# Gated cross-attention and FP8 feed-forward block: the order in which weights and activations are loaded at the start

## Chip, cores and metric

The kernel runs on one core of one Trainium2 chip. The metric is the device time of one execution in microseconds (us).

## The reference

There are eight batch rows of 256 tokens with 1024 features. For each row:

```
q   = layernorm(x)
sim = ctx @ q^T / sqrt(256), softmax over the context positions
x   = x + tanh(g_xattn) * (sim^T-weighted sum of ctx)
n   = layernorm(x)
h   = silu(fq(n) @ gate^T) * (fq(n) @ up^T)      # inner size 2752
x   = x + tanh(g_ffn) * (fq(h) @ down^T)
```

`fq` divides by a scale, clips to 448 and rounds to FP8 (e4m3) and back. The weights hold FP8 values stored as f32.

## The kernel before

The weights stay in SBUF as bf16 for the whole kernel: `w_gate` and `w_up` in 11 "pairs" of 256 inner columns (the last one, the tail, has 192), and `w_down` in 22 blocks of 128. They arrive once, by GpSimd's DMA queue, which reads f32 from HBM and writes bf16. Everything else (`x`, the transposed `xT`, the context `ctx_sb` and the transposed context `ctxT`) is loaded per batch row by SyncE's (SP's) queue, into single buffers for `xT`, `ctxT` and `ctx_sb` and two for `x`.

A batch row has two parts. The attention part: statistics and centring of `xT` on VectorE (L558), scores on TensorE (L368, from `xT` and `ctxT`), softmax, the attention products (L385, from `ctx_sb`), a second norm, the rounding to FP8 and the transposes of it (L396). The feed-forward part: for each of 11 pairs the gate product and the up product (both L410; the last pair has L415 and L417 too), then the down products (L432), four groups of 22 matmuls. The attention of row b+1 is woven by hand into the feed-forward of row b. Only row 0's attention stands alone at the start, with dummy matmuls (L375) in its gaps that keep TensorE busy.

TensorE's program has these waits on weights: pair p's gate product waits for both halves of pair p (`s_wgu[p]`), the first down matmul for `s_wd[0]` (blocks 0 to 10) and the twelfth for `s_wd[1]` (blocks 11 to 21). `w_down` is the scratch of row 0's rounding, so its load waits for `s_q` (all four quantised pieces of row 0).

SP issues at the start x, xT, ctxT (two halves with a semaphore each), ctx of row 0 and x of row 1, then xT and ctxT of row 1 when row 0's scores are done, and ctx of row 1 when its attention is done. Then a loop of three passes with two rows each calls `row`, which issues the loads for row b+2 and the stores of row b. GpSimd issues pairs 0 and 1 right away, computes two inverse roots for row 0's norm, then issues pairs 2 to 7, two more roots, the rest of the pairs and the down weights.

Of the kernel before, what the change touches and what calls it, by code (L numbers as in the profile page):

```python
# [21 lines left out]
BATCH, SEQ, DIM, INNER = 8, 256, 1024, 2752  # L22
TT = SEQ // P
# [15 lines left out]
def gated_xattn_ffn(nc, x, x_t, ctx, ctx_t, scalars, gate_main, gate_tail, up_main, up_tail,  # L39
# [5 lines left out]
    with es:  # L45
# [6 lines left out]
        def sem(name):  # L52
            return es.enter_context(nc.semaphore(name))
# [52 lines left out]
        s_ctxt = [sem(f"ctxT_loaded{h}") for h in range(2)]  # L106
        s_wgu = [sem(f"gate_up_weights{p}") for p in range(PAIRS)]
        s_wd = [sem(f"down_weights{h}") for h in range(2)]
# [49 lines left out]
        @block.sync  # L158
        def _(sp):
            sp.dma_start(sc[:, :], scalars.to_broadcast([P, 8])).then_inc(s_scal, 16)  # L160

            def load_x(a, t, odd):
                sp.dma_start(xs[odd][:, t, :], x[bass.ds(a, 1), t * P:(t + 1) * P, :].rearrange("o p n -> p (o n)"))\
                    .then_inc(s_x[odd][t], 16)

            def load_xt(a):
                sp.dma_start(xT[:, :, :], x_t[bass.ds(a, 1), :, :, :].rearrange("o p k n -> p (o k) n"))\
                    .then_inc(s_xt, 16)

            def load_ctxt(a):  # L170
                for h in range(2):
                    ks = slice(4 * h, 4 * h + 4)
                    sp.dma_start(ctxT[:, ks, :], ctx_t[bass.ds(a, 1), :, ks, :].rearrange("o p k n -> p (o k) n"))\
                        .then_inc(s_ctxt[h], 16)

            def load_ctx(a):
                sp.dma_start(ctx_sb[:, :, :], ctx[bass.ds(a, 1), :, :].rearrange("o (t p) n -> p (o t) n", p=P))\
                    .then_inc(s_ctx, 16)

            def store(b, t, odd):  # L180
                sp.wait_ge(s_out, NG * b + HALVES * (t + 1))
                sp.dma_start(out[bass.ds(b, 1), t * P:(t + 1) * P, :].rearrange("o p n -> p (o n)"), xs[odd][:, t, :])\
                    .then_inc(s_store[t], 16)

            def store_half(b, g, odd):
                t, h = divmod(g, HALVES)
                sp.wait_ge(s_out, NG * b + g + 1)
                sp.dma_start(out[b, t * P:(t + 1) * P, h * 512:(h + 1) * 512], xs[odd][:, t, h * 512:(h + 1) * 512])\
                    .then_inc(s_store[t], 16)

            def row(b, odd, following):
                if following:
                    sp.wait_ge(s_score, TT * b + 2 * TT)
                    load_ctxt(b + 2)
                    sp.wait_ge(s_att, NG * b + 2 * NG)
                    load_ctx(b + 2)
                for t in range(TT):
                    store(b, t, odd)
                    if following and t == 0:
                        sp.wait_ge(s_q, NJ * b + 2 * NJ)  # L200
                        load_xt(b + 2)
                    if following:
                        sp.wait_ge(s_store[t], 16 * b + 16)
                        load_x(b + 2, t, odd)

            for t in range(TT):
                load_x(0, t, 0)
            load_xt(0)
            load_ctxt(0)
            load_ctx(0)  # L210
            for t in range(TT):
                load_x(1, t, 1)
            sp.wait_ge(s_score, TT)
            load_xt(1)
            load_ctxt(1)
            sp.wait_ge(s_att, NG)
            load_ctx(1)
            with sp.Fori(0, BATCH - 3, 2) as b:
                row(b, 0, True)
                row(b + 1, 1, True)  # L220
            row(BATCH - 2, 0, False)
            for g in range(NG):
                store_half(BATCH - 1, g, 1)
            for t in range(TT):
                sp.wait_ge(s_store[t], 16 * (BATCH - 1 + HALVES))

        @block.gpsimd
        def _(pool):
            pool.memset(w_down[DTAIL:P, KI - 1, :], 0.0).then_inc(s_pad, 1)
            pool.wait_ge(s_pad, 1)  # L230
            pool.memset(nhalf[:, :], -0.5).then_inc(s_const, 1)
            pool.memset(ident[:, :], 0.0).then_inc(s_ident, 1)
            pool.memset(ident_b[:, :], 0.0).then_inc(s_ident, 1)
            pool.wait_ge(s_const, 1)
            pool.wait_ge(s_ident, 2)
            for m in (ident, ident_b):
                pool.affine_select(out=m[:, :], in_=m[:, :], compare_op=ALU.not_equal, fill=1.0,
                                   base=0, pattern=[[-1, P]], channel_multiplier=1).then_inc(s_const, 1)

            def inverse_root(n, t):  # L240
                pool.wait_ge(s_var, n + 1)
                pool.tensor_tensor(rstd[:, t:t + 1], veps[:, t:t + 1], nhalf[:, t:t + 1], ALU.pow)\  # L242
                    .then_inc(s_rstd, 1)

            def load_pair(p):
                pool.dma_start(w_gate[:, p, :, :], gate_main[:, p, :, :]).then_inc(s_wgu[p], 16)
                pool.dma_start(w_up[:, p, :, :], up_main[:, p, :, :]).then_inc(s_wgu[p], 16)


            load_pair(0)  # L250
            load_pair(1)
            for t in range(TT):
                inverse_root(t, t)
            for p in range(2, FULL - 2):
                load_pair(p)
            for t in range(TT):
                inverse_root(TT + t, t)
            for p in range(FULL - 2, FULL):
                load_pair(p)
            pool.dma_start(w_gate[:, FULL, :, 0:TAIL], gate_tail).then_inc(s_wgu[FULL], 16)  # L260
            pool.dma_start(w_up[:, FULL, :, 0:TAIL], up_tail).then_inc(s_wgu[FULL], 16)
            half = KI // 2
            pool.wait_ge(s_q, NJ)
            pool.dma_start(w_down[:, 0:half, :], down_main[:, 0:half, :]).then_inc(s_wd[0], 16)
            pool.dma_start(w_down[:, half:KI - 1, :], down_main[:, half:KI - 1, :]).then_inc(s_wd[1], 16)
            pool.dma_start(w_down[0:DTAIL, KI - 1, :], down_tail).then_inc(s_wd[1], 16)
            with pool.Fori(1, BATCH) as a:
                for n in range(2 * TT):
                    inverse_root(2 * TT * a + n, n % TT)
# [558 lines left out]
```

## Time and profile before

| | |
|---|---|
| median of 3 runs | 631.51 us (631.0 to 631.93) |
| profiled execution, first to last instruction | 629.7 us; its own device time was not recorded apart, the median lies 1.8 us above the span |
| busy: TensorE, VectorE, ScalarE, GpSimd | 607.2, 482.2, 197.9, 37.9 us |
| mean granted TensorE clock | 0.989 of full speed |
| moved by DMA | 59.17 MB written by the queues, 67.38 MB read from HBM |

The times of the profile are microseconds from the first instruction. Row 0's feed-forward begins at 47.14 us. "PEclk" is the TensorE clock that was granted, as a share of full speed (2.4 GHz); "DMA share" is the mean busy share of 16 DMA engines, which can exceed 1 when packets overlap; GB/s counts written bytes.

### The profile page before, as it was taken

The page shows a single profiled execution, that of the slowest core. Times are in us where ns is not written, and L with a number is a line of the kernel's source. Part 1 is how long each engine was busy: PE and PEld are TensorE (multiplying, and loading weights), DVE is VectorE, ACT ScalarE, POOL GpSimd, SP SyncE. Part 2 cuts the span into 40 slices and gives each one's busy share as a digit, 9 for nine tenths or more (in the row PEclk, how much of TensorE's full clock was granted, in tenths as well). Part 3 has the DMA queues.
Part 4 walks back from the last instruction along what each step waited for, and adds up shares of the span by engine and source line. Part 5 has one row for each costly group of instructions (what it writes and reads, how often), then busy time and mean ns, then how long its engine had stood idle before and what let it go on. Part 6 is the DMA issues. An engine that isn't in the chain of part 4 may idle for free.

```text
span 629.7 us, 11308 instructions
## 1 busy us (share of the span) xinstructions
PE 607.2 (96%) x4478; PEld 444.2 (71%) x4478; DVE 482.2 (77%) x1045; ACT 197.9 (31%) x241; POOL 37.9 (6%) x67
## 2 busy tenths in 40 slices
PE   4999995999999999999999999999999999999997
PEld 4688874478674877568684786658775686848863
DVE  4297789457897868968699678978689687995771
ACT  0073324222144233332244222441343322442210
POOL 7032000000000100000000000001000000000000
PEclk9899999899999999999999999999999999999999
DMA  8999999040302222050220412031120500000001
GB/s 250 280 288 237 232 240 220 36 168 21 114 1 97 104 67 67 0 184 16 67 67 33 167 56 77 0 133 67 67 67 0 200 0 0 0 33 35 2 1 68
DMA packets 16023, 59.17 MB, mean 94 GB/s; under 512 B 3648, under 2 KB 3648, under 8 KB 14720
## 3 DMA queue, kind: packets, MB, share of 16 engines
q1 hardware_dynamic: 10672, 41.95, 18.3%
q0 software_dynamic: 5328, 16.91, 13.5%
q8 instruction: 15, 0.25, 0.2%
q14 instruction: 8, 0.07, 0.0%
HBM read 67.38 MB, written 8.39 MB: 120 GB/s over the span
## 4 chain that ended last, share of the span: by engine, by line
PE 93%; DVE 2%; DMA 2%; another core or an unknown queue 1%; ACT 0%; issue 0%; SPq 0%; POOL 0%
PE ps_down L432 25%; PE ps_up L410 23%; PE ps_gate L410 23%; PE ps_misc L368 9%; PE ps_misc L385 8%; PE ps_misc L396 2%; DMA ctxT<-ctx_t 2%; PE ps_gate L415 1%; DVE stats L528 0%; DVE x_row L586 0%; PE ps_down L375 0%; PE ps_misc L357 0%; ACT w_down L288 0%; DVE w_down L660 0%
## 5 line engine op out<-in xcount | busy, mean ns | idle before, releaser
L432 PE MATMUL ps_down<-w_down,hq 128*128 128x512 bf16 x704 | 158.8, 383 | 8.1 <-DMA w_down<-down_tail 7.8
L410 PE MATMUL ps_up<-qT,w_up 128*128 128x256 bf16 x1344 | 161.0, 273 | 1.1 <-ACT qT L296 1.1
L410 PE MATMUL ps_gate<-qT,w_gate 128*128 128x256 bf16 x1344 | 161.1, 273 | 0.0
L410 PEld LDWEIGHTS ps_up<-qT,w_up 128*128 128x128 bf16 x1344 | 130.8, 98 | 22.5 <-issue 5.6
L410 PEld LDWEIGHTS ps_gate<-qT,w_gate 128*128 128x128 bf16 x1344 | 131.1, 98 | 19.0 <-issue 4.2
L432 PEld LDWEIGHTS ps_down<-w_down,hq 128*128 128x128 bf16 x704 | 68.0, 99 | 90.3 <-DMA w_down<-down_tail 8.3
L305 ACT ACTIVATE act_sb<-ps_gate,fac 128x512 f32<-128x512 f32 x80 | 54.7, 685 | 206.3 <-DVE hq L647 148.9
L606 DVE SCALAR_TENSOR_TENSOR act_sb<-ps_up,fac,act_sb 128x512 f32<-128x512 f32 x80 | 59.9, 749 | 34.3 <-PE ps_up L410 28.6
L368 PE MATMUL ps_misc<-ctxT,xT 128*128 128x256 f32 x256 | 59.3, 391 | 4.3 <-DMA ctxT<-ctx_t 4.2
L632 DVE SCALAR_TENSOR_TENSOR act_sb<-hmag,act_sb 128x512 f32<-128x512 bf16 x88 | 60.5, 687 | 1.1
L642 DVE SCALAR_TENSOR_TENSOR hq<-hmag,act_sb 128x512 bf16<-128x512 bf16 x88 | 59.9, 681 | 0.0
L385 PE MATMUL ps_misc<-ctx_sb,qrow 128*128 128x512 f32 x128 | 57.5, 593 | 0.9 <-DVE qrow L578 0.9
L368 PEld LDWEIGHTS ps_misc<-ctxT,xT 128*128 128x128 f32 x256 | 49.4, 196 | 12.0 <-issue 5.1
L680 DVE SCALAR_TENSOR_TENSOR x_row<-ps_down,fac,x_row 128x512 f32<-128x512 f32 x32 | 24.0, 749 | 44.2 <-PE ps_down L432 44.0
L242 POOL TENSOR_TENSOR rstd<-veps,nhalf 128x1 f32<-128x1 f32 x32 | 21.7, 678 | 488.7 <-DVE veps L534 488.7
L288 ACT ACTIVATE zmag<-x_row,nm2r,rs2r 128x1024 bf16<-128x1024 f32 x28 | 34.7, 1238 | 51.6 <-DVE qrow L673 51.2
L296 ACT ACTIVATE qT<-ps_misc 128x1024 bf16<-128x1024 bf16 x32 | 31.7, 1015 | 56.5 <-PE ps_misc L396 56.5
L528 DVE BATCH_NORM_STATS2 stats<-x_row 128x6 f32<-128x512 f32 x64 | 41.1, 684 | 8.7 <-DMA x_row<-x 8.1
L385 PEld LDWEIGHTS ps_misc<-ctx_sb,qrow 128*128 128x128 f32 x128 | 23.1, 190 | 24.6 <-issue 23.4
L621 DVE TENSOR_SCALAR hmag<-act_sb 128x512 uint16<-128x512 uint16 x88 | 37.0, 420 | 0.3
L667 DVE SCALAR_TENSOR_TENSOR qrow<-zmag,xT 128x1024 bf16<-128x1024 bf16 x28 | 34.2, 1220 | 0.8 <-PE ps_misc L396 0.6
L290 ACT ACTIVATE xT<-x_row,nm,rs 128x1024 f32<-128x1024 f32 x28 | 34.3, 1226 | 0.0
(66 smaller groups left out, 395.5 us busy)
## 6 DMA issues: line engine op xcount, KB each, us to landing
x_row<-x SPq DMA_DIRECT2D x16, 512.0 KB, 5.2
xT<-x_t SPq DMA_DIRECT2D x8, 1024.0 KB, 4.8
ctxT<-ctx_t SPq DMA_DIRECT2D x16, 512.0 KB, 4.8
ctx_sb<-ctx SPq DMA_DIRECT2D x8, 1024.0 KB, 4.9
out<-x_row SPq DMA_DIRECT2D x14, 512.0 KB, 2.7
w_gate<-gate_main POOLq DMA_DIRECT2D x10, 512.0 KB, 32.2
w_up<-up_main POOLq DMA_DIRECT2D x10, 512.0 KB, 34.5
w_down<-down_main POOLq DMA_DIRECT2D x1, 2816.0 KB, 46.3
```

What stands on the lines that cost most here:

```text
L288: act.activation(zmag_slot(a, j), xs[odd][:, t, :], ACT.Identity, bias=nm2r[:, t, w:w + 1], scale=rs2r[:, t, w:w + 1]).then_inc(s_zmag, 1)
L290: act.activation(z_slot(a, j), xs[odd][:, t, :], ACT.Identity, bias=nm2[:, t, w:w + 1], scale=rs2[:, t, w:w + 1]).then_inc(s_z, 1)
L305: act.activation(act_sb[:, p % 2, :], ps_gate[p % 2][:, :], ACT.Silu, scale=fac[:, 2:3]).then_inc(s_silu, 1)
L368: m = pe.matmul(ps_misc[t][:, 0:SEQ], xT[:, k, t * P:(t + 1) * P], ctxT[:, k, :], start=(k == 0), stop=(k == KD - 1))
L385: m = pe.matmul(ps_misc[(g + 1) % 2][:, :], probs[:, t, c * P:(c + 1) * P], ctx_sb[:, t, h * 512:(h + 1) * 512], start=(t == 0), stop=(t = ...
L410: m = pe.matmul(bank[p % 2][:, i * SEQ:(i + 1) * SEQ], wt[:, p, k, i * P:(i + 1) * P], qT[:, w, k, :], start=(k == 0), stop=(k == KD - 1))
L432: m = pe.matmul(ps_down[g % 2][:, :], hq[:, k, t * P:(t + 1) * P], w_down[:, k, h * 512:(h + 1) * 512], start=(k == 0), stop=(k == KI - 1))
L528: return mark(dve.bn_stats(stats[:, t, h, :], xs[odd][:, t, h * 512:(h + 1) * 512]))
L606: dve.scalar_tensor_tensor(out=v, in0=ps_up[p % 2][:, :], scalar=fac[:, 3:4], in1=v, op0=ALU.mult, op1=ALU.mult).then_inc(s_h, 1)
L621: at["exponent"] = mark(dve.tensor_scalar(hmag[:, p % 2, :].bitcast(u16), high, 0x7F80, 0x0040, ALU.bitwise_and, ALU.bitwise_or))
L632: at["sum"] = mark(dve.scalar_tensor_tensor(out=v, in0=hmag[:, p % 2, :], scalar=ROUND, in1=v, op0=ALU.mult, op1=ALU.add))
L642: at["rounded"] = mark(dve.scalar_tensor_tensor(out=hq_pair(p), in0=hmag[:, p % 2, :], scalar=-ROUND, in1=act_sb[:, p % 2, :], op0=ALU.mul ...
```

## The change

SP waits for the whole second half of the down weights before it issues row 2's transposed context (once, in the call of `row` for b = 0); what SP issues after it stands behind this wait. For that, SP's loop is written out, so that b is a number. GpSimd computes row 0's first two inverse roots first, then waits until both halves of row 0's transposed context have landed, and issues pairs 0 and 1 and the rest only then.

```diff
             def row(b, odd, following):
                 if following:
                     sp.wait_ge(s_score, TT * b + 2 * TT)
+                    if isinstance(b, int) and b == 0:
+                        sp.wait_ge(s_wd[1], 32)
                     load_ctxt(b + 2)
                     sp.wait_ge(s_att, NG * b + 2 * NG)
                     load_ctx(b + 2)
@@
-            with sp.Fori(0, BATCH - 3, 2) as b:
-                row(b, 0, True)
-                row(b + 1, 1, True)
+            for b in range(BATCH - 2):
+                row(b, b % 2, True)
@@
+            for t in range(TT):
+                inverse_root(t, t)
+            for h in range(2):
+                pool.wait_ge(s_ctxt[h], 16)
             load_pair(0)
             load_pair(1)
-            for t in range(TT):
-                inverse_root(t, t)
             for p in range(2, FULL - 2):
                 load_pair(p)
```

## Rows read from the trace of the kernel before

**Rows 1.** The page: busy time of each engine; DMA share in 40 slices of 15.7 us.
```profile
PE 607.2 (96%) x4478; PEld 444.2 (71%) x4478; DVE 482.2 (77%) x1045; ACT 197.9 (31%) x241; POOL 37.9 (6%) x67
...
DMA  8999999040302222050220412031120500000001
```

**Rows 2.** Waits of TensorE, whole span: us in total, times, longest.
```profile
PE ps_down L432 <- DMA w_down<-down_tail: 7.8, 1, 7.8
PE ps_misc L368 <- DMA ctxT<-ctx_t: 4.2, 1, 4.2
```

**Rows 3.** The page: software (GpSimd's) queue, HBM bytes, issues of two activation arrays.
```profile
q0 software_dynamic: 5328, 16.91, 13.5%
HBM read 67.38 MB, written 8.39 MB: 120 GB/s over the span
...
ctxT<-ctx_t SPq DMA_DIRECT2D x16, 512.0 KB, 4.8
ctx_sb<-ctx SPq DMA_DIRECT2D x8, 1024.0 KB, 4.9
```

**Rows 4.** Stages: window, its length, busy us by engine, PEclk, DMA share, GB/s.
```profile
3.00:4.00 1.00, 0.96 (x10) 0.96 (x11) 0.25 (x3) 0.20 (x1) 0.96 (x2) 1.00 0.70 222
7.00:8.00 1.00, 0.90 (x17) 0.72 (x13) 1.00 (x4) 0.00 (x0) 0.57 (x1) 1.00 1.13 397
8.00:9.00 1.00, 0.00 (x0) 0.00 (x0) 0.93 (x4) 0.00 (x0) 0.00 (x0) 1.00 1.01 291
19.00:20.00 1.00, 1.00 (x3) 0.82 (x4) 0.00 (x0) 0.00 (x0) 0.00 (x0) 0.50 1.07 299
60.00:72.00 12.00, 12.00 (x82) 10.57 (x81) 9.62 (x24) 3.31 (x5) 1.12 (x1) 1.00 1.06 213
96.00:112.00 16.00, 8.16 (x68) 5.52 (x66) 14.63 (x29) 6.12 (x8) 0.00 (x0) 0.90 0.83 198
115.00:116.00 1.00, 1.00 (x5) 0.41 (x4) 0.00 (x0) 0.00 (x0) 0.00 (x0) 0.71 0.00 0
```

**Rows 5.** Timeline from the start to row 0's products: start, us, what, idle before.
```profile
3.04 0.70 POOL L246 DMA_DIRECT2D w_gate<-gate_main  x1
...
9.48 1.28 PE L375 MATMUL ps_down<-ident_b 128*128 128x128 bf16 x20
10.53 2.48 DVE L558 TENSOR_TENSOR xT<-xT,ps_misc 128x512 f32<-128x512 f32 x4 [0.73 <-DMA xT<-x_t]
...
14.97 9.84 PE L368 MATMUL ps_misc<-ctxT,xT 128*128 128x256 f32 x32 [4.21 <-DMA ctxT<-ctx_t]
...
26.80 7.13 PE L385 MATMUL ps_misc<-ctx_sb,qrow 128*128 128x512 f32 x16 [0.87 <-DVE qrow L578]
...
47.14 1.91 PE L410 MATMUL ps_gate<-qT,w_gate 128*128 128x256 bf16 x16
...
63.52 1.91 PE L410 MATMUL ps_gate<-qT,w_gate 128*128 128x256 bf16 x16
...
86.26 0.38 SPq L177 DMA_DIRECT2D ctx_sb<-ctx  x1
```

**Rows 6.** Timeline of TensorE around row 0's down products.
```profile
101.14 2.54 PE L432 MATMUL ps_down<-w_down,hq 128*128 128x512 bf16 x11
111.52 9.28 PE L432 MATMUL ps_down<-w_down,hq 128*128 128x512 bf16 x33 [7.84 <-DMA w_down<-down_tail]
...
121.53 4.91 PE L432 MATMUL ps_down<-w_down,hq 128*128 128x512 bf16 x22
```

**Rows 7.** Issues L247 at 0 to 20 us (two rows), L177 at 80 to 100.
```profile
L247 POOL DMA_DIRECT2D w_up<-up_main x8: 536/564/616, 3.7 to 15.3; - x8
DMA to landing us min/median/max: 13.0/33.7/50.4
...
DMA to landing us min/median/max: 25.0/25.0/25.0
```

**Rows 8.** The chain that ended last: row 2's scores (start, us).
```profile
148.02 6.91 PE ps_misc L368 x32
```

## The prediction

> **What bounds the kernel now.** The page's share of busy time comes first, and it nearly ends the search: TensorE is busy for 96% of the span [rows 1]. So a gain has to come out of the few microseconds in which it isn't. The waits of TensorE are the second view. It lists seven, each counted once, together 18.7 us, and two of them are long: 7.8 us for the down weights and 4.2 us for the first transposed context [rows 2]. A wait that happens once in eight rows lies in row 0 or before it, so the change has to be read there.
>
> The third view is the traffic. The page's queues and issue sizes give the bytes [rows 3]. The weights land as 16.91 MB of bf16, but they are read as f32, since the HBM read of 67.38 MB is twice 16.91 plus 33.55 MB of activations. So they weigh 33.8 MB on the read side. A row's four activation arrays are 1024 KB each, 4.19 MB together. The stages tell the rate [rows 4]. At 7 to 8 us the queues write 397 GB/s, and at 60 to 72 us, where there are weights alone, 213 GB/s written, which is 426 GB/s read; in both the DMA share is about 1. The engines are full and the unit to count in is bytes read.
>
> Now the account until the down weights are in. It holds rows 0 and 1 (8.39 MB), the transposed context and context of row 2 (2.10 MB) and all the weights (33.8 MB), 44.3 MB. The flow begins at about 3.3 us (222 GB/s in the slice from 3 to 4 us) and the waiting matmul starts at 111.52 us [rows 4, 6]. 44.3 MB in 108.2 us is 0.410 MB/us. The first sixth of the kernel is one long transfer, and TensorE catches up with it at the down products: 11 matmuls at 101.14 us, then nothing until 111.52 [rows 6]. After that no wait of TensorE is on the list, so what comes out of this stall comes off the end of the kernel.
>
> **Part 1, the third row's loads behind the down weights.** SP now waits for both semaphore counts of the second down half before it issues the transposed context of row 2, and the context stands behind that. In the trace of before, the context was issued at 86.26 us and took 25.0 us to land, so until 111.3 us, together with the down weights [rows 5, 7]. All 2.10 MB therefore went through before the stall ended. At 0.410 MB/us they cost 5.12 us. Bounds: at the 0.426 of the pure weight stretch 4.9 us. From below, the engines are not all full at the end, with a share of 0.83 over 96 to 112 us, so 2.7 us of their time was already empty [rows 4]; if the slowest engine gains nothing from what the others drop, 2.4 us is left. I take 5.1, since the slices of the page have the DMA engines at 8 or 9 tenths from the start to 110 us [rows 1].
> What stands behind the new wait on SP: row 2's context, the stores of row 0, and then xT and x of row 2. The stores wait for the down products anyway. The transposed context of row 2 would be issued at about 107 us and has 2 MB to share the queues with; even at 25 us it is in by 132. It is wanted at 148.02 less the gain, about 143 [rows 8]. The cover is some 11 us at worst, and without cover each late microsecond would cost one.
>
> **Part 2, the weights behind the first transposed context.** Before, the weights were issued at 3.04 us [rows 5]. The written rate falls from 397 to 291 GB/s at 8 us, with the share at 1 [rows 4]; this is where packets that are read as f32 and written as bf16 enter. So there are 5.0 us from the issue to the flow. Until then the activations had the engines, afterwards they shared them, and the first half of the transposed context came only at 14.97 us.
> After, activations alone flow. 0.22 MB are in by 4 us; x and xT (2.10 MB), plus half of the transposed context make 2.62 MB, in at 4 + 2.40/0.41 = 9.9 us, and the second half at 11.1. The scores then wait for the warm-up matmuls, which end at 10.76, and for the first centring, which began at 10.53 us before [rows 5]. VectorE had waited 0.73 us for xT there, so it begins at 9.8 and has the first of its four pieces (2.48/4) done at 10.4. The scores start at 10.8 instead of 14.97, 4.2 us earlier. TensorE does not go idle, so it keeps its full clock. Before, it had idled 4.21 us and the granted clock was 0.50 (1.2 GHz) still at 19 to 20 us [rows 4, 5]; the scores took 9.84 us with it, and the same 32 matmuls of row 2 took 6.91 [rows 5, 8]. That is 2.9 more, 7.1 us together. The attention starts at 19.7 instead of 26.80, row 0's gate products at 40.0 instead of 47.14. Its context of 1.05 MB is in at 11.1 + 2.6 = 13.7 us, or 16.3 if it has to share, so it is covered.
> Does the later start starve row 0? The cruellest order puts all 8.39 MB of rows 0 and 1 ahead of the weights. Pair p, 2.10 MB read, is then in at 3.3 + (8.39 + 2.10(p+1))/0.41. As a test in before: pair 7 comes out at 64.7, and its last half was issued at 15.3 us and landed 50.4 later, at 65.7 [rows 7]. Pair 4 has the least room: in at 49.4, wanted at 63.52 - 7.1 = 56.4 [rows 5]. So 7 us of cover. GpSimd's 16 issues at 0.70 us or less end by 23 us, while the next inverse root is wanted only in the second half of the attention; the two roots moved ahead cost nothing, since they wait for the same statistics.
> What is new is a hole. The weights are issued at about 11.5 us and flow at 11.5 + 5.0 = 16.5. The activations issued at the start, 5.24 MB, last until 4 + 5.02/0.41 = 16.2. A hole of 0.3 us, at most 1.2 if the landing of the transposed context is told late. I take 0.4. It is a loss of one for one, as the engines are the bound.
> The Trainium skill (DMA: Bandwidth & Descriptors, Specifications) gives about 1 us to the first byte on the GpSimd path. By that there would be no hole and the sum would be 0.4 us better; this trace has 5.0, from the drop in the written rate, and it decides.
>
> **Where the 7.1 us go.** TensorE reaches the down products at 101.14 - 7.1 = 94.0. The first down half is in 5.51 MB / 0.41 = 13.4 us ahead of the last byte, so at 93.4; the 11 matmuls end at 96.6. The last byte is in at 111.5 - 5.1 + 0.4 = 106.8. The stall grows from 7.8 to 10.2 us and eats the whole gain of the head. What counts is 4.7 us.
>
> **Clock after the stall.** Before, the 33 matmuls after the stall took 9.28 us against 4.91 for 22 at full clock, so 7.4 for 33 and 1.9 us lost; the clock came back within 115 to 116 us [rows 4, 6]. After the longer stall it is down as well. After the first idle time it was still down 5.0 us after the restart, after this one it came back after some 4 (0.71 over the slice from 115 us). A low stretch costs half its length. So I take the same 1.9 us, with 0 as the bound below and 2.5 or a little over above.
>
> **Part 3, SP's program written out.** SP drops its loop and register arithmetic; no transfer moves in order. SP spends its time waiting for results. Zero, hidden by TensorE's work of every later row; 0.3 us either way as a bound, at the start or end of the program.
>
> **Sum.** -5.1 + 0.4 + 0 = -4.7 us. On the profiled execution, 629.7 us of span becomes 625.0. The median of the runs shown is 1.8 us above that span, and with the same surroundings it becomes 626.8.
>
> **Rivals.**
> *The activations were riding for nothing.* If row 2's 2.10 MB only filled empty engine time, the down weights keep their time: 631.5 + 0.4 = 631.9, no change. For it: the share of 0.83 at the end. Against it: the context landed with the last weights, so both stood in one line. The Trainium skill (the same page, Queues, rings and completion order) says that each engine goes round its queues packet by packet; by this rule the weights pay for each foreign packet, and the 25.0 us agree. Chance 0.06.
> *The hole is larger.* The weights find idle engines for 3 to 5 us, since the issue itself is slow: 629.5 to 631. Against it: the activations queued at the start cover until 16. Chance 0.05.
> *Slower: the weight queue keeps its own pace.* If it takes no more when the activations are gone, the delay of its start from 3.04 to about 11.5 us is passed on in full, 8.5 - 5.1 = +3.4, 634.9 us. It decides for slower from a hole of 5.1 us. Against it: alone it reads 426 GB/s, all that the engines give. Chance 0.05.
> *Larger gain.* The clock returns sooner after the stall, or the engines without mixed traffic end evenly and reach 0.426 MB/us: 42.2/0.426 + 3.3 = 102.4 us at best, 622.4 to 624.6. Chance 0.05.
> The forecast has the remaining 0.79.
>
> **Range.** Low end: -4.7 with the whole 1.9 us of clock loss and 0.3 us of the hole gone, 624.6. High end: only 2.4 us of gain with a hole of 0.3, 629.4. This holds the forecast's 0.79, which is what a range of 8 in 10 asks for. 0.2% of the time is 1.3 us, about what a measurement of this kernel tells from no change. Faster 0.89 (forecast, larger gain, larger hole), same 0.06, slower 0.05.
>
> **What the profile will show.** Scores at about 10.8 us for 7 us with clock 1.0; row 0's gate at 40; the first down matmuls at 94; a wait of about 10 us ended by the down tail at 106.8; ctxT of row 2 issued right there, landed by 115; no wait of TensorE in rows 1 to 7. The prediction fails if the tail lands later than 109 us, if a weight pair shows up among TensorE's waits, or if the granted clock stays at 0.50 well past 112 us.

## The result and the profile after

| | before | after |
|---|---|---|
| median | 631.39 us (631.0 to 631.93, 4 runs) | 625.57 us (625.34 to 626.25, 4 runs) |
| span of the profiled execution | 629.7 us | 624.0 us |
| ratio | | 0.9907, 95% interval 0.9893 to 0.9921 |

The change saves 5.8 us where 4.7 were forecast. The waits of TensorE in the changed kernel are the first view to look at (us in total, times, longest). L435 are the down products and L371 the scores, three lines further down than before.

```profile
PE ps_down L435 <- DMA w_down<-down_tail: 8.2, 1, 8.2
...
PE ps_misc L371 <- DMA ctxT<-ctx_t: 0.7, 1, 0.7
```

Beside [rows 2], the wait for the first transposed context has gone from 4.2 to 0.7 us, but the wait for the down weights is longer, 8.2 us instead of 7.8. The sum of the two waits fell by only 3.1 us, so these two rows don't show the gain. The timeline of TensorE, in the same places as [rows 5, 6], shows where the gain lies.

```profile
11.43 7.14 PE L371 MATMUL ps_misc<-ctxT,xT 128*128 128x256 f32 x32 [0.71 <-DMA ctxT<-ctx_t]
...
20.56 7.13 PE L388 MATMUL ps_misc<-ctx_sb,qrow 128*128 128x512 f32 x16 [0.87 <-DVE qrow L581]
...
40.90 1.91 PE L413 MATMUL ps_gate<-qT,w_gate 128*128 128x256 bf16 x16
...
95.11 2.32 PE L435 MATMUL ps_down<-w_down,hq 128*128 128x512 bf16 x10
105.60 9.64 PE L435 MATMUL ps_down<-w_down,hq 128*128 128x512 bf16 x33 [8.18 <-DMA w_down<-down_tail]
...
121.17 4.91 PE L435 MATMUL ps_down<-w_down,hq 128*128 128x512 bf16 x21
```

(Some matmul records are missing, so a count of 10 stands for 11, and where the first of a group is missing its start is told some 0.2 us late.) The scores take 7.14 us instead of 9.84, and row 0's gate products begin at 40.90 instead of 47.14: 6.2 us gained. TensorE carries this to the down products: 94.9, since the first record is missing in the row of 95.11, against 101.14. Then it waits. What comes out of the wait is the time at which the last weight byte is in: 105.60 against 111.52, 5.9 us. The 33 matmuls after it take 9.64 us instead of 9.28, so 5.6 are left, and the span is 5.7 shorter. The profiled execution is the slowest of the four runs of the changed kernel; their spans are 623.2 to 624.0 us.

The stages (window, length, busy us by engine, PEclk, DMA share, GB/s written) show the entry of the weights and the clock:

```profile
15.00:16.00 1.00, 1.00 (x6) 0.90 (x5) 0.58 (x2) 0.19 (x1) 1.00 (x3) 1.00 1.00 410
16.00:17.00 1.00, 1.00 (x6) 0.87 (x6) 0.00 (x0) 0.47 (x2) 1.00 (x2) 1.00 1.16 328
17.00:18.00 1.00, 1.00 (x7) 0.87 (x6) 0.00 (x0) 0.00 (x0) 1.00 (x3) 1.00 1.07 217
100.00:102.00 2.00, 0.00 (x0) 0.00 (x0) 1.97 (x5) 1.17 (x2) 0.00 (x0) 0.54 0.86 184
109.00:110.00 1.00, 1.00 (x4) 0.45 (x3) 0.00 (x0) 0.00 (x0) 0.00 (x0) 0.50 1.06 434
110.00:111.00 1.00, 1.00 (x6) 0.37 (x4) 0.00 (x0) 0.00 (x0) 0.00 (x0) 0.81 0.95 381
```

The written rate halves between 16 and 18 us while the DMA share stays at 1: the activations are done, packets that are read as f32 and written as bf16 take over, and there is no hole between them. The granted clock falls to 0.50 (1.2 GHz) during the wait and comes back only within 110 to 111 us: 0.81 over this slice leaves 0.4 us of it at the low clock, so some 4.8 us after TensorE has restarted. GpSimd's timeline has the issue of the first weights:

```profile
13.16 0.71 POOL L247 DMA_DIRECT2D w_gate<-gate_main  x1 [3.62 <-DMA ctxT<-ctx_t]
```

and SP's the release of row 2's transposed context, right at the end of TensorE's wait:

```profile
105.64 0.80 SPq L173 DMA_DIRECT2D ctxT<-ctx_t  x2
```

### The profile page after: what moved, and what is told of

It is laid out like the page before. It is cut to its first block, busy times and chain, and to the rows that moved or that the text cites. A ratio compares the mean times of both kernels' runs of the same rounds, so it can differ in the third digit from the quotient of the medians.

```text
span 624.0 us, 11168 instructions
## 1 busy us (share of the span) xinstructions
PE 603.6 (97%) x4455; PEld 443.7 (71%) x4478; DVE 482.1 (77%) x1045; ACT 197.9 (32%) x241; POOL 37.3 (6%) x67
## 4 chain that ended last, share of the span: by engine, by line
PE 93%; DVE 2%; DMA 1%; another core or an unknown queue 1%; issue 1%; ACT 0%; SPq 0%; POOL 0%
PE ps_down L435 25%; PE ps_up L413 24%; PE ps_gate L413 24%; PE ps_misc L371 9%; PE ps_misc L388 8%; PE ps_misc L399 2%; DMA ctxT<-ctx_t 1%; PE ps_gate L418 1%; DVE stats L531 0%; DVE x_row L589 0%; PE ps_down L378 0%; PE ps_misc L360 0%; ACT w_down L291 0%; DVE w_down L663 0%
## 5 line engine op out<-in xcount | busy, mean ns | idle before, releaser
L435 PE MATMUL ps_down<-w_down,hq 128*128 128x512 bf16 x681 | 155.4, 383 | 10.5 <-DMA w_down<-down_tail 8.2
L435 PEld LDWEIGHTS ps_down<-w_down,hq 128*128 128x128 bf16 x704 | 68.0, 99 | 90.9 <-DMA w_down<-down_tail 8.7
L371 PE MATMUL ps_misc<-ctxT,xT 128*128 128x256 f32 x256 | 56.7, 379 | 0.7 <-DMA ctxT<-ctx_t 0.7
L371 PEld LDWEIGHTS ps_misc<-ctxT,xT 128*128 128x128 f32 x256 | 47.9, 190 | 7.2 <-DVE xT L561 1.0
```

The source lines that it names most:

```text
L371: m = pe.matmul(ps_misc[t][:, 0:SEQ], xT[:, k, t * P:(t + 1) * P], ctxT[:, k, :], start=(k == 0), stop=(k == KD - 1))
L435: m = pe.matmul(ps_down[g % 2][:, :], hq[:, k, t * P:(t + 1) * P], w_down[:, k, h * 512:(h + 1) * 512], start=(k == 0), stop=(k == KI - 1))
```

## Experiments

All ratios are against the kernel before, run on the same chip in the same session. Its median was 631.39 us beside the changed kernel, 631.33 beside the next four and 631.13 beside the last four, so medians from different sessions are compared to some 0.3 us. The edits below are shown against the changed kernel, that of SP's loop against the kernel before.

| kernel | median us | ratio, 95% interval | span us |
|---|---|---|---|
| changed kernel | 625.57 | 0.9907 (0.9893 to 0.9921) | 624.0 |
| SP's part alone | 623.89 | 0.9883 (0.9868 to 0.9898) | 621.9 |
| GpSimd's part alone | 631.23 | 0.9999 (0.9990 to 1.0008) | 628.7 |
| SP's loop written out alone | 631.96 | 1.0010 (1.0001 to 1.0020) | 629.5 |
| row 2's context alone behind the down weights | 628.67 | 0.9961 (0.9947 to 0.9974) | 626.3 |
| changed, TensorE busy through the wait | 623.85 | 0.9886 (0.9870 to 0.9901) | 621.5 |
| changed, half of group 1 in the wait | 624.1 | 0.9889 (0.9873 to 0.9904) | 621.9 |
| changed, all groups' halves in the wait | 616.83 | 0.9783 (0.9761 to 0.9805) | 615.9 |
| the same without GpSimd's part | 623.4 | 0.9873 (0.9855 to 0.9892) | 621.5 |

The theory going in was that the DMA engines are full until the last down byte, so that time is counted in bytes ahead of it, and what TensorE gains before it is eaten by the wait. The rivals were that the activations rode for nothing, and that the head's gain was what reached the end.

**SP's part alone.** GpSimd's program is that of before:

```diff
-            for t in range(TT):
-                inverse_root(t, t)
-            for h in range(2):
-                pool.wait_ge(s_ctxt[h], 16)
             load_pair(0)
             load_pair(1)
+            for t in range(TT):
+                inverse_root(t, t)
```

> SP's part alone: row 2's transposed context behind the down weights, loop written out, weights issued at 3 us as before. If the DMA engines are full until the last down byte, 2.10 MB at 0.410 MB/us leave: 5.1 us less, 626.3 us, TensorE's wait for the down weights shrinks from 7.8 to about 2.7 us because TensorE still reaches the down products at 101. If the activations rode for nothing: 631.4. The changed kernel gained 5.8 us, 0.7 more than the bytes; if that comes from the order of the first transfers, this run stays at -5.1, if it comes from the end of the weights' transfer without mixed traffic, this run has all 5.8.

It gained 7.4 us, more than the whole change and more than any theory had said. Its timeline at the scores (L369) and the down products (L433):

```profile
18.96 7.24 PE L369 MATMUL ps_misc<-ctxT,xT 128*128 128x256 f32 x24 [1.03 <-DMA ctxT<-ctx_t]
...
102.73 2.32 PE L433 MATMUL ps_down<-w_down,hq 128*128 128x512 bf16 x10
105.80 7.30 PE L433 MATMUL ps_down<-w_down,hq 128*128 128x512 bf16 x33 [0.75 <-DMA w_down<-down_tail]
...
119.03 4.91 PE L433 MATMUL ps_down<-w_down,hq 128*128 128x512 bf16 x21
```

The last byte comes at 105.80, 5.7 us before [rows 6] and 0.2 us after the changed kernel's. So the rival that the activations rode for nothing is dead: the bytes alone bring 5.7 us. The rest is in the row after the wait: 33 matmuls in 7.30 us, not 9.28 or 9.64. TensorE arrives at 102.73 and barely waits. Of the 7.1 us by which the wait is shorter than before, 5.7 are the bytes; 1.4 come from a head that was later in this execution than before, as the second half of row 0's transposed context landed late and TensorE waited for it once more (the first row). The time doesn't seem to hang on that: the four runs lie within 0.3 us. The stage shows a full clock over the wait:

```profile
104.00:106.00 2.00, 1.25 (x6) 0.41 (x5) 1.99 (x4) 0.00 (x0) 0.00 (x0) 1.00 0.18 35
```

From this followed a new theory: the order of the weights in the changed kernel isn't merely eaten by the wait, it costs. It brings TensorE to the wait earlier (6.2 us beside the kernel before, 7.6 beside this profile), TensorE idles, the clock falls, and the first matmuls after the wait run at half speed.

**GpSimd's part alone.** SP's program is that of before, GpSimd's that of the change.

> GpSimd's part alone: weights behind the first transposed context, SP as before. If the end of the weights' transfer is what counts, the head's 6 us are eaten by the stall: scores at 11.4 and row 0's gate at 41 as in the changed kernel, the wait for the down weights grows from 7.8 to about 13.5 us, time 630.8 to 631.4 (0 to 0.6 us better). If the head's gain reaches the end of the kernel: 625.3. If a hole in the traffic costs: above 631.7.

```profile
20.75 7.13 PE L387 MATMUL ps_misc<-ctx_sb,qrow 128*128 128x512 f32 x16 [0.87 <-DVE qrow L580]
```

```profile
110.98 8.92 PE L434 MATMUL ps_down<-w_down,hq 128*128 128x512 bf16 x33 [11.59 <-DMA w_down<-down_tail]
```

These rows of its timeline, at the attention and after the down wait (L434), show a head 6.1 us earlier and a last byte at 110.98, 0.5 us earlier. A wait of 1.8 us for the first down half and one of 11.6 for the second hold all but that. The time is unchanged within 0.1%. The rival that the head reaches the end (625.3) is dead.

**SP's loop written out, nothing else.**

```diff
-            with sp.Fori(0, BATCH - 3, 2) as b:
-                row(b, 0, True)
-                row(b + 1, 1, True)
+            for b in range(BATCH - 2):
+                row(b, b % 2, True)
```

> SP's loop written out and nothing else. No transfer changes place and SP only waits: 631.4, within 0.3 us. If the loop's register work or its reload of instructions delayed a load that matters: 0.5 us or more less.

The ratio is 1.0010 with an interval that just leaves out 1: at most 0.2% slower, 0.6 us by the medians, twice the 0.3 that was allowed. The span of its profile is 629.5 us, 0.2 below that of before, and no wait in it differs by more than 0.3. No row explains the 0.6 us, and it stays open whether it is there.

**Half of the bytes.**

```diff
                     sp.wait_ge(s_score, TT * b + 2 * TT)
-                    if isinstance(b, int) and b == 0:
-                        sp.wait_ge(s_wd[1], 32)
                     load_ctxt(b + 2)
                     sp.wait_ge(s_att, NG * b + 2 * NG)
+                    if isinstance(b, int) and b == 0:
+                        sp.wait_ge(s_wd[1], 32)
                     load_ctx(b + 2)
```

> The changed kernel with the wait for the down weights put one step later: row 2's transposed context (1.05 MB) goes ahead of the down weights again, only its context (1.05 MB) stays behind them. By the bytes the down weights come 1.05/0.410 = 2.6 us later than in the changed kernel: 628.1 us. If only the context, the transfer that shared the line with the large down packets, was harmful: 625.6. If only the transposed context was: 631.

```profile
108.56 8.98 PE L435 MATMUL ps_down<-w_down,hq 128*128 128x512 bf16 x33 [10.15 <-DMA w_down<-down_tail]
```

The wait ends 3.0 us later than in the changed kernel for 1.05 MB, and 2.4 us earlier than with GpSimd's part alone (110.98), which has the other 1.05 MB in front as well. Each megabyte costs 2.3 to 2.8 us, whichever of the two transfers it is in. The median, 628.67, lies 0.6 us above the expectation.

**TensorE busy through the wait.** This is the direct test of the new theory. The dummies write to a PSUM bank that nobody reads then.

```diff
+                if first(b):
+                    down(b, 0, 0, KI // 2)
+                    pe.wait_ge(s_h, PAIRS - 1)
+                    for _ in range(130):
+                        pe.matmul(ps_up[1][:, 0:P], ident_b[:, :], ident_b[:, :], start=True, stop=True)
+                    down(b, 0, KI // 2, KI - 4)
+                else:
+                    down(b, 0, 0, KI - 4)
```

> The changed kernel with 130 dummy matmuls (128 columns, some 0.057 us each, 7.4 us) into a free PSUM bank between the eleventh and the twelfth down matmul, so TensorE is busy through the wait and the data still comes at 105.6. SP's part alone ended in the wait at the same time (105.8) and was 2.1 us shorter in span; its 33 matmuls after the wait took 7.30 us, the changed kernel's 9.64. If the idle time before them and the clock it costs are the reason: 9.64 becomes 7.3 and the time 623.3 us. If the 33 matmuls were slow because row 2's loads run beside them or for the order of the loads: 625.6.

```profile
97.20 7.42 PE L481 MATMUL ps_up<-ident_b 128*128 128x128 bf16 x130
105.41 7.29 PE L435 MATMUL ps_down<-w_down,hq 128*128 128x512 bf16 x33 [0.79 <-DMA w_down<-down_tail]
```

With 130 dummy matmuls between the two halves, the data comes at 105.41 as in the changed kernel, and the 33 matmuls take 7.29 us as in SP's part alone. The time is 623.85 us, 623.3 expected. Row 2's loads run beside these matmuls as before (their issue is at 105.45), so neither they nor the order of the loads were what slowed them. The theory is shown: the idle time costs some 2 us on top of itself. The spans of all timed runs of the changed kernel lie at 623.2 to 624.0 us, those of this one at 621.5 to 621.7 with a mean granted clock of 0.999 or 1.0.

**Half of group 1 in the wait.** If the last byte sets the end, everything behind it is on the path, and work that needs nothing of it should go in front.

```diff
+                if first(b):
+                    down(b, 0, 0, KI // 2)
+                    down(b, 1, 0, KI // 2)
+                    down(b, 0, KI // 2, KI)
+                else:
+                    down(b, 0, 0, KI - 4)
+                    down(b, 1, 0, KI // 2)
+                    down(b, 0, KI - 4, KI)
```

> The changed kernel with the first eleven matmuls of down group 1 moved ahead of the wait for the second down half. They take 2.4 us at full clock and need nothing that isn't there. If all that stands behind the last weight byte is on the path: 2.4 us less, 623.2 us; 622 or lower if the shorter idle time also spares the clock. If a later wait (VectorE's rounding of row 1) takes over: 625.6.

```profile
105.66 7.48 PE L435 MATMUL ps_down<-w_down,hq 128*128 128x512 bf16 x22 [5.60 <-DMA w_down<-down_tail]
```

The gain is 1.5 us by the medians, and as much by the middle of the spans (623.45 and 621.9 us); the two profiled executions differ by 2.1. That is short of 2.4. The 11 matmuls have left the path, but the 22 that follow the wait take 7.48 us where 22 at full clock take 4.91, so 2.6 us are lost to the clock, as much as in the changed kernel or slightly more. 5.6 us of idle time were enough for it. The stages have the clock at 1.00 until 104 us and at 0.51 from there, so it fell at 104, some 1.6 us before the wait ended:

```profile
102.00:104.00 2.00, 0.00 (x0) 0.00 (x0) 1.97 (x2) 1.46 (x2) 0.00 (x0) 1.00 0.58 117
104.00:106.00 2.00, 0.34 (x1) 0.13 (x2) 1.05 (x3) 0.92 (x1) 0.00 (x0) 0.51 0.17 31
```

The hope that this shorter wait spares the clock failed. It was spared where the wait was 0.75 or 0.79 us; lengths between that and 5.6 weren't tried.

**All groups' halves in the wait.** Row 0 is written apart: the first halves of all four groups and the first two transposes of row 1 in front of the second down half. Groups 2 and 3 sum in `ps_gate[1]` and `ps_up[1]`, VectorE rounds row 1 before it adds the residuals, and row 1's second pair waits until these banks are read.

```diff
+                if first(b):
+                    down(b, 0, 0, KI // 2)
+                    down(b, 1, 0, KI // 2)
+                    pe.wait_ge(s_silu, PAIRS - 1)
+                    pe.wait_ge(s_h, PAIRS - 1)
+                    down(b, 2, 0, KI // 2)
+                    q_transposes(a, 0)
+                    down(b, 3, 0, KI // 2)
+                    q_transposes(a, 1)
+                    down(b, 0, KI // 2, KI)
+                    q_transposes(a, 2)
+                    down(b, 1, KI // 2, KI)
+                    down(b, 2, KI // 2, KI)
+                    q_transposes(a, 3)
+                    down(b, 3, KI // 2, KI)
+                    return
...
+                bank = ps_down[g % 2]
+                if first(b):
+                    bank = (ps_down[0], ps_down[1], ps_gate[1], ps_up[1])[g]
...
+                if p == 1 and not first(b):
+                    pe.wait_ge(s_out, NG * b - 1 + w)
```

> The changed kernel with the first halves of all four down groups of row 0 (44 matmuls, 9.5 us at full clock) and the first two transposes of row 1 ahead of the second down half; groups 2 and 3 sum in two banks of the gate and up products, VectorE rounds row 1 ahead of the residuals. Work and transfer then end nearly together: 95.1 + 9.5 + 0.9 = 105.5. Behind the last byte stand 44 matmuls and two transposes, 10.4 us, so row 1 begins at some 116.5 instead of 126.4: 616 us. If x of row 2, which is stored and loaded later relative to it, holds VectorE up: 617 to 619. If the end of row 0 was not what the rest waits for: 623 or more.

```profile
102.19 2.54 PE L440 MATMUL ps_up<-w_down,hq 128*128 128x512 bf16 x11
104.58 0.62 PE L399 MATMUL ps_misc<-ident_b,qrow 128*128 128x128 bf16 x8
105.48 2.55 PE L440 MATMUL ps_down<-w_down,hq 128*128 128x512 bf16 x11 [0.29 <-DMA w_down<-down_tail]
...
115.99 1.91 PE L415 MATMUL ps_gate<-qT,w_gate 128*128 128x256 bf16 x16
...
124.49 1.92 PE L415 MATMUL ps_gate<-qT,w_gate 128*128 128x256 bf16 x16 [1.35 <-DVE act_sb L630]
...
121.86 1.29 DVE L552 BATCH_NORM_STATS2 stats<-x_row 128x6 f32<-128x512 f32 x2 [4.91 <-DMA x_row<-x]
```

616.83 us, the fastest version of all: 8.7 us below the changed kernel by the medians, 7.8 by the ratios, and 2.2% below the kernel before (1.95 to 2.39% by the interval). The wait has shrunk to 0.29 us; every matmul of the rows shown runs at full clock, 11 in 2.54 or 2.55 us, and row 1 begins at 115.99 (116.5 expected). Row 1 begins 10.4 us earlier than in the changed kernel, but the span is only 8.1 shorter, as TensorE now waits for VectorE in row 1: for 1.35 us in the last of its rows shown, and in smaller pieces up to row 2's scores. From row 1's first gate product to the end of these scores it takes 25.1 us, where the changed kernel takes 22.9. Behind it stands the case that the expectation named: VectorE itself waits 4.91 us for x of row 2 (the last row, of VectorE's timeline), a wait that it doesn't have in the changed kernel. Its runs spread more than the others', 616.3 to 619.8 us, and the profiled one (618.49) is one of the two slow ones, so the others may lose less in row 1; why they spread wasn't tried.

**The same with GpSimd's part undone.**

> As e7_all_groups, but GpSimd issues the weights at 3 us as before, so TensorE reaches the down products at 102.7 instead of 95.1, with the second down half in at 105.8. Now TensorE's own work from there, 88 matmuls at 0.216 us and four transposes at 0.45, sets the end of row 0: 102.7 + 19.0 + 1.8 = 123.5, 622.9 us. Beside 616 for e7_all_groups that would show that the order of the first transfers is worth 6 to 7 us as soon as the stall is filled, and nothing (or less) while it isn't. If the two come out alike, the head's start doesn't matter even then.

```profile
101.19 4.91 PE L438 MATMUL ps_down<-w_down,hq 128*128 128x512 bf16 x22
...
122.56 1.91 PE L413 MATMUL ps_gate<-qT,w_gate 128*128 128x256 bf16 x16
```

623.4 us, 622.9 expected. TensorE arrives at 101.19, 1.5 us earlier than expected (the 102.7 came from the late head in the profile of SP's part), and has its own work to the end, without a wait for the weights. So the order of the first transfers has three prices. Beside SP's part it costs 1.7 us (625.57 against 623.89; 1.5 by the ratios), without it it is worth nothing (631.23 against 631.33), and with the wait filled it is worth some 6 us (616.83 against 623.4, so 6.6 by the medians; 5.7 by the ratios and 5.6 by the profiled spans). Here too VectorE waits for x of row 2, 3.9 us, and TensorE loses 1.2 us by it before the end of row 2's scores.

## Why the prediction was right, and where it wasn't

**What bounds the kernel.** Right: the account in bytes read, with the wait for the down weights as the only place in which it shows. Half the bytes gave about half, and from row 1 on TensorE waits for no transfer and no other engine in either kernel.

**Part 1, 5.1 us for 2.10 MB.** The mechanism held, the term was too small. With the weights' order fixed, the last byte moved by 5.7 us (SP's part alone against before) and by 5.4 (changed kernel against GpSimd's part alone). That is 0.37 to 0.39 MB/us for these bytes, not the mean of 0.410, so dividing by the mean was slightly off. Why they are dearer wasn't tried. The fear that the engines' empty time at the end would swallow part of it (the bound of 2.4 us) didn't come true, though the empty time is there. Over the last three to four microseconds before the last byte the DMA share is 0.56 and 0.25 in the kernel before (108 to 110 and 110 to 111 us) and 0.59 and 0.16 in the changed one (102 to 104 and 104 to 106). This thin end moved with the rest instead of taking up the gain. So the engines are not full up to the last byte, and what evening out this end would bring wasn't tried.

**Part 2, a head 7.1 us earlier, a hole of 0.4.** The head came 6.2 us earlier. The scores started at 11.43, not 10.8, because the transposed context landed later than the sum had it: TensorE had the first half at 11.4 us (9.9 in the sum), and GpSimd's wait for both halves ended at 13.16 (11.1). The scores then took 7.14 us, not 6.91. The hole didn't appear: from the issue at 13.16 to the halving of the written rate at 16 to 17 us it is 3 to 4 us, not the 5.0 of before, and the activations lasted until then. Instead of the 0.4 lost, the order of the first transfers brought the last byte 0.2 us (beside SP's part) to 0.5 us (without it) earlier. The 0.2 is within the scatter of such profiles: with the same loads it came at 105.60, 105.41, 105.66 and 105.48.

**Where the head's gain goes.** Right that the wait eats it: 8.2 us of wait in the changed kernel, 11.6 with GpSimd's part alone. The 10.2 of the forecast were 2.0 too many, as TensorE came 0.9 us later than forecast and the last byte 1.2 earlier.

**Clock after the stall.** This is the step that missed. "So I take the same 1.9 us" compared the changed kernel only with before, and for these two it is nearly true (9.64 us against 9.28 for 33 matmuls, so 2.3 lost against 1.9). But the cost had been priced as a constant of the kernel, when it is there after a long wait and gone after a short one, and the wait was just what the two parts pull in opposite directions. Part 1 alone removes 5.7 of the 7.8 us of wait by its bytes (7.1 in its profile, with the late head) and the clock loss with it, 7.4 us in all; part 2 brings the idle time back. A forecast for the parts by these sums would have been 5.1 us for SP's part and nothing more.

**Part 3, SP's program written out, 0 with 0.3 either way.** The run of it alone came out 0.6 us slower by the medians, with an interval that just leaves out no change. If that is there, it is in the changed kernel too, and no row shows where.

**The total.** The span fell by 5.7 us against 4.7. The last byte came 5.9 us earlier against 4.7 (bytes 0.3 to 0.6 more, no hole 0.4, earlier flow 0.2 to 0.5), and the clock took back 0.4 against 0. So the forecast was close because its largest term was, not because large errors met; the error of the head (6.2 for 7.1) cost nothing, since the wait eats the head.

The Trainium skill (TensorE: Matmul & The Clock Gate, Loop structure matters more than you think) sets a loop whose matmuls wait for a DMA, after which they run cold, against one whose matmuls stay back to back. This case agrees, with 9.64 us for 33 matmuls after 8.2 us of wait and 7.30 after 0.75. Here a single wait was enough, once in a kernel that is 97% busy.

## What to carry to other kernels

When a transfer's last byte sets the end, count every byte ahead of it, and put what isn't needed yet behind it; then look at what stands behind it on the engine and move into the wait all that doesn't need that byte. A gain on an engine that runs into a wait isn't merely worth nothing: it lengthens the idle time and can cost the clock afterwards, so the same edit was worth -1.7, 0 or some +6 us by what else was in the kernel. Measure the parts of a change alone.

## What wasn't expected of the hardware

The loss after the wait did not grow with the wait. Against the 7.30 us that 33 matmuls take at full clock it was 2.0 us after 7.8 us of wait, 2.3 after 8.2, 1.7 after 10.15 and 1.6 after 11.6, and 2.6 (over 22 matmuls) after 5.6. It was gone after 0.75 and 0.79. What sets the differences between 1.6 and 2.6 stays open.

The activations didn't land in the order in which they were issued. In the changed kernel some 3.9 MB were in by 13.16 us (133, 430, 442, 293, 393 and 416 GB/s over the stages of 2 us from 2 us on), and yet row 0's transposed context, the end of the first 3.15 MB, landed only then. The context of row 0 and x of row 1, issued at 3.8 to 5.4 us, must have had the other 0.7 MB. The sum of the prediction counted as if transfers were served in their order.
